# Two masked attention layers on one core: all split products in one ring of three PSUM banks

### Which function is being tuned?

```
# layer 0
lQ = masked_x @ Wlq;  lK = x @ Wlk;  lV = x @ Wlv + blv
gQ = masked_x @ Wgq;  gK = mean(x) @ Wgk;  gV = mean(x) @ Wgv + bgv
es = masked_x @ Wes;  eV = masked_x @ Wev + bev
s  = where(adj, lQ @ lK.T / 16, -1e9);  g = gQ @ gK.T / 16
m  = max(rowmax(s), g, es)
den = exp(s - m).sum() + exp(g - m) + exp(es - m)
x1 = layernorm(x + maximum((exp(s-m) @ lV + exp(g-m) * gV + exp(es-m) * eV) / den, masked_x))
# layer 1
q, k, v = x1 @ Wq.T, x1 @ Wk.T, x1 @ Wv.T
attn = where(adj.T, softmax(where(adj.T, q @ k.T, -1e30)), 0)
out = layernorm(x1 + attn @ v)
```

### Which lines change?

Keys, values, rows (the transposed `masked_x`), edge rows, queries and scores all take the next bank of the same three banks (`Banks` numbers them in one order), and three semaphores (`bank_mm`, `bank_high`, `bank_done`) replace the ones of each kind. Queries go from PSUM straight into `q_split` and no longer through DRAM; values are staged in the value ring `vring` and stored one pair at a time. In layer 0, key groups 1 to 7 and the 16 value pairs are made in the 20 lead steps beside the scores, and rows, edge rows and queries of block b some 22 to 25 steps ahead of it. For layer 1, key groups 0 to 6 and the queries are made in the loop of layer 0, and the scores of its pairs 0 to 13 too; between the loops lie its value products, key group 7 and six pairs of scores.

```diff
-EXP_LEAD = 2
-NEXT_KEYS = STEPS - PAIRS - 2
-EARLY = 6
+TOTAL = 2 * STEPS
+LATE = {STEPS - 4: STEPS + 12, STEPS - 3: STEPS + 13}
+BETWEEN = range(STEPS + 14, STEPS + LEAD)
+def scored_at(step):
+    if step in LATE:
+        return LATE[step]
+    g = step + LEAD
+    return g if 0 <= g < TOTAL and not STEPS + 12 <= g < STEPS + LEAD else None
+def keys_at(step):
+    if step % 2 == 0 and -20 <= step <= -8:
+        return 0, (step + 22) // 2
+    if step % 2 == 0 and STEPS - 32 <= step <= STEPS - 24:
+        return 1, (step - STEPS + 32) // 2
+    return {STEPS - 21: (1, 5), STEPS - 6: (1, 6)}.get(step)
+def values_at(step):
+    return step + 19 if 0 <= step + 19 < PAIRS else None
...
+def queries_at(step):
+    return block_at(step, -22) or None
...
+            def free_bank(*item):
+                n = banks.number(*item)
+                wait_past(pe, bank_done, n - SBANKS + 1)
+                return bank(n)
...
+            def value_products(layer, i):
...
+                pe.wait_ge(bank_done, banks.number("keys", layer, i // 2, 1) + 1)
+                dst = free_bank("values", layer, i)
...
             def step(t):
...
+                if t >= 0:
+                    values_product(t)
+                if keys_at(t):
+                    key_products(*keys_at(t))
+                if values_at(t) is not None:
+                    value_products(0, values_at(t))
+                if rows_at(t):
+                    row_transposes(rows_at(t))
+                if edges_at(t):
+                    edge_products(*edges_at(t))
+                if queries_at(t):
+                    query_products(queries_at(t))
...
+                if scored_at(t) is not None:
+                    scores(scored_at(t))
...
             for t in range(-LEAD, STEPS):
-                step(0, t)
-            key_transposes(1, EARLY)
-            for g in range(BLOCKS - 1):
-                value_products(1, g)
-            for b in range(4):
-                query_products(1, b)
-            pe.wait_ge(qp_out, BLOCKS + 4)
-            key_transposes(1, BLOCKS - 1)
-            value_products(1, BLOCKS - 1)
-            for b in range(4, BLOCKS):
-                query_products(1, b)
-            pe.wait_ge(qp_out, 2 * BLOCKS)
-            for t in range(-LEAD, STEPS):
-                step(1, t)
+                step(t)
...
+            for i in range(13):
+                value_products(1, i)
+            key_products(1, BLOCKS - 1)
+            value_products(1, 13)
+            scores(BETWEEN[0])
+            scores(BETWEEN[1])
+            value_products(1, 14)
+            value_products(1, 15)
+            scores(BETWEEN[2])
+            max_transposes(BLOCKS)
+            scores(BETWEEN[3])
+            max_broadcast(BLOCKS)
+            scores(BETWEEN[4])
+            scores(BETWEEN[5])
+            for t in range(STEPS, TOTAL):
+                step(t)
...
+            def values_high(layer, i):
+                src = full_bank("values", layer, i)
+                k = staged(layer, i)
+                if stored(layer, i) > 1:
+                    act.wait_ge(out_v[k], 16 * (stored(layer, i) - 1))
...
+            def queries_high(b):
+                act.wait_ge(bank_mm, banks.number("queries", b, 1) + 1)
+                for h in range(H):
+                    src = full_bank("queries", b, h)
+                    copy(q_split[:, b % 2, 0, h], src).then_inc(bank_high, 1)
...
             def step(t):
                 s, p = scored_at(t - 1), shifted_at(t)
                 if s is not None:
                     mask_scores(s)
+                    if s % PAIRS == PAIRS - 1:
+                        running_max(s)
                 if p is not None:
                     shift_scores(p)
-                if s.real:
+                if s is not None and s % PAIRS < PAIRS - 1:
                     running_max(s)
```

More of the change, by code:

```diff
@@ new lines, in rows_at, with edges_at, __init__, add @@
+def rows_at(step):
+    b = block_at(step, -25)
+    return b if b is not None and 1 <= b < BLOCKS else None
+def edges_at(step):
+    if step in (-11, -10):
+        return 0, 2 * (step + 11)
+    for k in range(2):
+        b = block_at(step, -24 + k)
+        if b is not None and 1 <= b < BLOCKS:
+            return b, 2 * k
+    return None
+def queries_at(step):
+    return block_at(step, -22) or None
+class Banks:
+    def __init__(self):
+        self.filled, self.split = {}, {}
+        self.halves("keys", 0, 0)
+        self.halves("rows", 0)
+        self.halves("queries", 0)
+        for step in range(-LEAD, TOTAL):
+            if keys_at(step):
+                self.halves("keys", *keys_at(step))
+            if values_at(step) is not None:
+                self.add("values", 0, values_at(step))
+            if rows_at(step):
+                self.halves("rows", rows_at(step))
+            if edges_at(step):
+                b, tile = edges_at(step)
+                self.add("edge", b, tile)
+                self.add("edge", b, tile + 1)
+            if queries_at(step):
+                self.halves("queries", queries_at(step))
+            if scored_at(step) is not None:
+                self.halves("scores", scored_at(step))
+            if step == STEPS - 1:
+                for i in range(13):
+                    self.add("values", 1, i)
+                self.halves("keys", 1, BLOCKS - 1)
+                self.add("values", 1, 13)
+                self.halves("scores", BETWEEN[0])
+                self.halves("scores", BETWEEN[1])
+                self.add("values", 1, 14)
+                self.add("values", 1, 15)
+                for g in BETWEEN[2:]:
+                    self.halves("scores", g)
+    def add(self, *item):
+        self.filled[item] = len(self.filled)
+        if item[0] not in ("scores", "edge"):
+            self.split[item] = len(self.split)
+    def halves(self, *item):
+        for half in range(2):
+            self.add(*item, half)
+    def number(self, *item):
+        return self.filled[item]
+    def high(self, *item):
+        return self.split[item]
@@ L69, in adj_resnorm @@
 def adj_resnorm(nc, a, out):
+    banks = Banks()
     with ExitStack() as ctx:
@@ L298, in load_m @@
[L298 to L308, removed]
@@ L327, in load_adj, with load_x, load_x1 @@
-            def load_adj(layer, t):
-                p = Pair(layer, t)
-                n = p.g // 2
+            def load_x(g):
+                src = x[g * QB:(g + 1) * QB, :].rearrange("(c p two) d -> p c (two d)", p=P, two=2)
+                sp.dma_start(xslab[g][:].rearrange("p (c two) d -> p c (two d)", two=2), src).then_inc(in_x[g], 16)
+            def load_x1(g):
+                if g == 0:
+                    sp.wait_ge(bank_mm, banks.number("edge", BLOCKS - 1, QT - 1) + 1)
+                else:
+                    sp.wait_ge(bank_mm, banks.number("keys", 1, g - 1, 1) + 1)
+                sp.wait_ge(out_rows, 16 * (g + 1))
+                sp.dma_start(x1slab[:], block_rows(x1, g)).then_inc(in_rows1, 16)
@@ L330, in load_adj, with load_masked @@
+            def load_masked(b):
+                if b:
+                    sp.wait_ge(bank_mm, banks.number("rows", b - 1, 1) + 1)
+                if b >= 3:
+                    sp.wait_ge(rows_used, b - 2)
+                sp.dma_start(rows_of(rows_max), block_rows(masked_x, b)).then_inc(in_m, 16)
+            def load_adj(n):
+                layer, i = n // (STEPS // 2), 2 * n % PAIRS
+                b = 2 * n // PAIRS % BLOCKS
                 wait_past(sp, mask_set, 2 * n - 2)
@@ L352, in block_rows, with store_v, load_v @@
-            def block_rows(t, b):
-                return t[b * QB:(b + 1) * QB, :].rearrange("(t p) d -> p t d", p=P)
-            def rows_of(t):
-                return t[:].rearrange("p (t d) -> p t d", t=QT)
+            def store_v(layer, i):
+                sp.wait_ge(bank_done, banks.number("values", layer, i) + 1)
+                k = staged(layer, i)
+                sp.dma_start(v_kept[layer][i], f32(vring[:, k])).then_inc(out_v[k], 16)
+            def load_v(g):
+                layer, i, k = g // STEPS, g % PAIRS, g % RING
+                if g % STEPS < PAIRS:
+                    for j in range(RING):
+                        final = [n for n in range(PAIRS) if staged(layer, n) == j][-1]
+                        sp.wait_ge(out_v[j], 16 * stored(layer, final))
+                wait_past(sp, pv_mm, g - RING + 1)
+                sp.dma_start(f32(vring[:, k]), v_kept[layer][i]).then_inc(in_v[k], 16)
@@ L613, in edge_products, with row_transposes @@
-            def edge_products(b):
+                w = w_v if layer == 0 else w_v2
+                pe.wait_ge(bank_done, banks.number("keys", layer, i // 2, 1) + 1)
+                dst = free_bank("values", layer, i)
+                for par in range(2):
+                    last = split_mm(dst[:, par * D:(par + 1) * D],
```

(231 more changed lines are left out.)

990 lines of the change are left out of this document (372 added, 618 removed).

### Where does the old version spend its time?

The page is one execution under the profiler, slowest core; times in us unless marked ns, Lnnn a source line. Parts: engine busy times, 40 slices in busy tenths (PEclk is TensorE's granted clock), DMA queues, the critical chain, the costliest instruction groups (busy, mean ns, idle before and its releaser), DMA issues.

```text
span 1754.6 us, 25584 instructions
## 1 busy us (share of the span) xinstructions
PE 1640.1 (93%) x10372; PEld 1486.8 (85%) x10372; DVE 1208.3 (69%) x1510; ACT 912.3 (52%) x953; POOL 664.8 (38%) x309
## 2 busy tenths in 40 slices
PE   7779999999999999999776999999999999999986
PEld 7767898989898989898776789898989899898976
DVE  4227868778787878877734496777777777777672
ACT  4213555555656555555452345555555565555554
POOL 4000244434344444445440014343444444444455
PEclk9889999999999999999998899999999999999998
DMA  9532444554455454544646234343444434344344
GB/s 333 193 131 73 118 129 133 145 145 144 139 145 147 131 158 126 169 124 139 212 145 253 108 102 132 116 145 122 132 132 127 145 121 145 110 138 132 111 131 133
DMA packets 185365, 250.64 MB, mean 143 GB/s; under 512 B 75296, under 2 KB 139680, under 8 KB 185248
## 3 DMA queue, kind: packets, MB, share of 16 engines
q1 hardware_dynamic: 185248, 249.01, 45.7%
HBM read 193.33 MB, written 38.86 MB: 132 GB/s over the span
## 4 chain that ended last, share of the span: by engine, by line
PE 73%; DVE 12%; issue 7%; ACT 4%; DMA 2%; POOL 1%; SPq 0%; POOLq 0%; ACTq 0%; DVEq 0%
PE ps_s L523 37%; PE ps_acc L695 10%; PE ps_acc L697 10%; PE ps_acc L696 10%; DVE slots L1021 4%; PE ps_acc L523 3%; DVE slots L975 3%; DVE run L992 2%; POOL probs_lo L484 1%; ACT slots L823 1%; DMA xslab<-in_x_dram 1%; DMA q_kept<-qstage 1%; ACT q_split L772 1%; DVE accs L1071 1%; PE ps_s L670 1%
## 5 line engine op out<-in xcount | busy, mean ns | idle before, releaser
L484 POOL TENSOR_TENSOR probs_lo<-slots,probs_hi 128x1024 fp32r<-128x1024 f32 x256 | 627.2, 2452 | 1020.9 <-ACT probs_hi L772 1020.8
L523 PE MATMUL ps_s<-q_split,keys_hi 128*128 128x512 f32 x2048 | 636.7, 392 | 3.9 <-DVE q_split L927 2.8
L695 PE MATMUL ps_acc<-vring,probs_hi 128*128 128x258 f32 x2048 | 588.2, 287 | 23.5 <-POOL probs_lo L484 20.6
L697 PE MATMUL ps_acc<-vring,probs_lo 128*128 128x258 f32 x2048 | 582.3, 284 | 0.0
L696 PE MATMUL ps_acc<-vring,probs_hi 128*128 128x256 f32 x2048 | 580.7, 284 | 0.0
L823 ACT ACTIVATE slots<-slots 128x1024 f32<-128x1024 f32 x256 | 271.6, 1061 | 577.8 <-DVE slots L1021 577.6
L975 DVE TENSOR_TENSOR slots<-ps_s,mask 128x512 f32<-128x512 f32 x512 | 348.6, 688 | 292.7 <-PE ps_s L523 290.4
L523 PEld LDWEIGHTS ps_s<-q_split,keys_hi 128*128 128x128 f32 x2048 | 369.5, 188 | 71.7 <-issue 3.0
L695 PEld LDWEIGHTS ps_acc<-vring,probs_hi 128*128 128x128 f32 x2048 | 389.5, 190 | 34.4 <-issue 26.4
L523 PE MATMUL ps_s<-q_split,keys_lo 128*128 128x512 f32 x1024 | 403.1, 394 | 0.0
L696 PEld LDWEIGHTS ps_acc<-vring,probs_hi 128*128 128x128 f32 x2048 | 393.4, 192 | 9.4
(11 more groups left out here) (107 smaller groups left out, 749.0 us busy)
## 6 DMA issues: line engine op xcount, KB each, us to landing
vring<-v_kept SPq DMA_DIRECT2D x256, 514.0 KB, 3.4
v_kept<-vstage SPq DMA_DIRECT2D x16, 1028.0 KB, 4.4
adj<-in_adj_dram SPq DMA_DIRECT2D x64, 256.0 KB, 2.9
q_kept<-qstage SPq DMA_DIRECT2D x16, 512.0 KB, 2.6
ebuf<-q_kept SPq DMA_DIRECT2D x16, 512.0 KB, 4.4
xslab<-in_x_dram SPq DMA_DIRECT2D x8, 512.0 KB, 7.2
mslab<-in_L_gnn_masked_x_dram SPq DMA_DIRECT2D x8, 512.0 KB, 4.7
e_kept<-estage SPq DMA_DIRECT2D x8, 512.0 KB, 2.9
```

Source lines behind the costliest of these rows:

```text
L484: nc.gpsimd.tensor_tensor(probs_lo[:, p.slot], pair_slot(p), f32(probs_hi[:, p.g % RING]), ALU.subtract).then_inc(p_lo, 1)
L523: last = nc.tensor.matmul(dst, lhs(i, h), rhs(j, h), start=n == 0, stop=n == len(terms) - 1)
L695: nc.tensor.matmul(acc[:, j, 0:W], hi, v[:, 0:W], start=first, stop=False, skip_group_check=True)
L697: last = nc.tensor.matmul(acc[:, j, 0:W], lo, v[:, 0:W], start=False, stop=final, skip_group_check=True)
```

### How long did it take before?

| | before |
|---|---|
| median of 3 runs | 1761.91 us (1758.55 to 1762.02) |
| profiled execution, own time / span | 1756.38 / 1754.6 us |
| mean granted TensorE clock | 0.978 |
| TensorE busy | 1640.1 us (93%), 10372 matmuls |
| VectorE busy | 1208.3 us (69%) |
| ScalarE busy | 912.3 us (52%) |
| GpSimd busy | 664.8 us (38%) |
| DMA | 250.64 MB, mean 143 GB/s |

### What was expected?

TensorE was taken to bound the kernel, with time to win only where it idles or runs below full clock: 1762 - 25 (lead-in) - 30 (around the end of layer 0) + 5 (bank waits) = 1712 us, between 1690 and 1738.

### Did it help?

The edit saved 3.4% of the run time.

| | before | after |
|---|---|---|
| median | 1761.97 us (1758.55 to 1762.51, 4 runs) | 1701.99 us (1700.05 to 1704.08, 4 runs) |
| profiled span | 1754.6 us | 1701.1 us |
| mean granted TensorE clock | 0.978 | 0.991 |
| TensorE busy | 1640.1 us (93%) | 1634.8 us (96%) |
| DMA | 250.64 MB | 232.31 MB |

The change is faster: the ratio is 0.9664, 95% interval 0.9646 to 0.9681, by medians 60 us. TensorE has the same 10372 matmuls; its idle time over the span fell from 1754.6 - 1640.1 = 114.5 us to 1701.1 - 1634.8 = 66.3 us.

The account below looks back on a forecast made before the run.

Parts of the forecast that it names:

- The bound: Whole kernel: TensorE, busy 98% of the long stretches at full clock, keeps almost all its work; only idle or slow-clock time can be won.
- The lead-in: 0 to 143 us, before the first scores: of 45 us of idling and lost clock 20 stay, a gain of 25.
- fill the waits of the rest: Lead-in: scores start behind one key group and one query block and fill the remaining work's waits; part of the 25 us.
- The end of layer 0 and the stage behind it: 800 to 1000 us: early layer 1 scores beside value products that wait for GpSimd; 21 of 51 us left, a gain of 30.
- Waits in the shared ring: Loop: rows, edges and queries moved into it add bank waits, a cost of 5 us.
- The rival: Loop: VectorE frees all banks in order, holding scores up 0.3 us in 256 steps, 77 us, ending near 1789; slower: chance 0.06.

### Why was the prediction right in its time and wrong in one of its reasons?

**The time.** Forecast were 1712 us, 1690 to 1738; measured 1702 us, a gain of 60 us where 50 were forecast. The main cause is that stages in which TensorE waited in a chain, and fell to a lower clock for it, no longer hold it up: the work is the same (10372 matmuls), and of the 53.5 us between the profiled spans 48.2 us are idle time, which fell from 114.5 to 66.3 us.

**The bound.** TensorE was said to bound the kernel, with its time to be won in its idle stages. That held. In the loop from 200 to 800 us it is busy for 591.6 us before and 592.1 us after.

**The lead-in, forecast 25 us: right in size, wrong in mechanism.** The step that failed says that scores start behind one key group and one query block and "fill the waits of the rest". The stage recovered 28 us, but not so. With keys and values put back ahead of all scores, the kernel took 1697.5 us, 4.5 us less than with the overlap: those keys and values had no waits worth filling. That the forecast of 25 us came close to 28 us is in part luck: it added up idle time and lost clock without asking which waits they were. The loss of before lay in the rows, queries and edge rows. Each block's query products waited 2.37 us for the low half of its rows, a chain of transposes, ScalarE and VectorE, and the granted clock was 0.62 in the products right behind the wait, so that twelve of them took 4.47 us instead of 2.74 us. Exchanging two lines of the kernel before, so that the edge products of the last block cover the wait, brought a block from 10.75 to 6.48 us and the whole kernel from 1759 to 1734.5 us. There the value products start 24 us earlier: nearly the whole gain of the lead-in without one score moved. In the changed kernel six of the eight blocks lie in the loop among value products and scores, where TensorE is as busy as before; this is how it got the same gain. The last 4 us or so were not taken apart.

The page "TensorE: Matmul & The Clock Gate" of the Trainium skill (section "Part 1: The HAM clock gate") says that the throttled state is the default and that activity releases the throttle; the trace agrees: with a wait in each block the granted clock, a mean over the levels of 1.2 and 2.4 GHz, was 0.87, and with the wait covered 0.98.

**The end of layer 0 and the stage behind it, forecast 30 us: right, with too short a chain.** The two recovered 14.1 + 14.0 = 28 us. Value products alone had outrun the engines that make their operands, and the 14 pairs of scores of layer 1 fill that: with them put back between the layers the kernel took 16 us more, TensorE was busy for 48.8 of the 60 us from 800 us on where it had been for 59.0, and its waits for GpSimd came back (7.4 us instead of 2.4). The forecast named GpSimd alone; it is the last link of a chain. From 800 to 900 us of the kernel before it was busy for 48 us only and waited 47.3 us for ScalarE, which waited 37.3 us for VectorE, busy with a block's epilogue. Of the other 14 us some 4 to 5 are the trip of the queries through DRAM, at least: in the kernel before, one load moved behind the query stores gave 3.8 us (ratio 0.9975, 0.9961 to 0.9990) and a stage of 124.0 instead of 128.6 us. The rest of it was not tried; the trace has it in waits and low clock beside the last epilogue, which now has value products of layer 1 beside it.

**Waits in the shared ring, forecast 5 us: the size is about right, the place is not.** They were forecast for rows, edges and queries moved into the loop. Between 200 and 800 us TensorE waited 2.8 us for key and query halves and 4.8 us for the row maximum, and idled 7.9 us in all, less than the 8.4 us of before. From its first value product to the end, layer 1 gave back 2.9 us. The rival, that VectorE frees the shared banks too late and costs 0.3 us in each of 256 steps, did not come about: VectorE was busy for 460 of these 600 us. That it frees a bank while the value products run, which use other banks, is the likely reason; no run tests it.

**What was not the cause.** DMA volume. With 32 extra copies of 512 KB, 249 MB in all as against 251 MB before the change, the kernel took 1702.7 us instead of 1702.0. These copies ran in the loops; in the lead-in the exchange of two lines gave its 24 us with every query store in place.

### What carries over to other kernels?

Before overlapping two stages, look for the chain inside each: a wait of 2.4 us that comes back with every block may be covered by an exchange of two lines, and it costs more than itself when TensorE's clock falls with it. Overlap pays where other engines set the pace, as the chain of VectorE, ScalarE and GpSimd did for value products alone; the engine that a wait names may itself be waiting, so follow it back. Beside a stage that already keeps TensorE busy overlap gave nothing here and cost 4 to 5 us. Price the work that moved between stages before reading their lengths: by length the lead-in gained 67 us, of which 39 were only moved.

### What did the runs show of the hardware?

A copy on VectorE from SBUF to SBUF, 128x512 f32, took 0.43 us where it ran alone and 2.5 us where GpSimd's subtraction had started just before it; it then ended 0.3 us behind that subtraction. The same copy, kernel before and kernel after (start us, us):

```profile
1308.96 0.43 DVE L1009 COPY max_rows<-row_max 128x512 f32<-128x512 f32 x1
...
1309.48 2.41 POOL L484 TENSOR_TENSOR probs_lo<-slots,probs_hi 128x1024 fp32r<-128x1024 f32 x1 [5.14 <-ACT probs_hi L772]
```

```profile
1339.83 2.40 POOL L543 TENSOR_TENSOR probs_lo<-slots,probs_hi 128x1024 fp32r<-128x1024 f32 x1 [1.18 <-ACT probs_hi L816]
1339.99 2.51 DVE L1051 COPY max_rows<-row_max 128x512 f32<-128x512 f32 x1
```

Over the 16 blocks the median went from 0.43 to 2.52 us. In the kernel before most copies start 0.5 us ahead of a subtraction; the two that started just behind one took 2.53 and 2.57 us. In the kernel after 14 of 16 start behind one, most likely because the running maximum of a block's last pair now comes earlier. TensorE waited 15.1 us for this copy in 14 waits. That is not all loss: before it waited 7.1 us for it in 2 waits and 15.7 us in 12 waits for VectorE's subtraction ahead of the running maximum's transposes, and the latter waits are gone. The page "VectorE: DVE Perf Modes" of the Trainium skill (section "Two Vector instructions with no wait between them") calls the second SBUF read interface, which a copy in a 2-port mode uses, shared with GpSimd; these rows fit that, though none shows in which mode the copy ran.
